# The keys' feature map of a linear-attention stage, from ScalarE and GpSimd to VectorE

**Profiler page.** How to read it: one execution, slowest core, us unless ns; L and a number is a source line. 1 busy time by engine, 2 the same in 40 slices (tenths; PEclk the granted TensorE clock), 3 DMA queues, 4 the chain that set the end, 5 groups by cost and what they waited for, 6 DMA issues and landing times. The chain is left out here.

```text
span 5624.6 us, 66525 instructions
## 1 busy us (share of the span) xinstructions
PE 4645.3 (83%) x22489; PEld 1709.6 (30%) x22489; DVE 3353.5 (60%) x4849; ACT 2575.1 (46%) x4680; POOL 1012.5 (18%) x936
## 2 busy tenths in 40 slices
PE   6949999795059999957499997678878949999889
PEld 3422222342023333223122222355543411222244
DVE  4346555335965555334688884335983359888543
ACT  2324555333003444412288885334432327888733
POOL 0000000000006778810000000035760000000000
PEclk8969999897579999967699998888988969999989
DMA  1010000000000000000100000020000010000000
GB/s 57 19 60 32 30 30 21 13 19 0 0 7 3 3 5 5 4 26 0 55 24 27 29 24 3 28 68 15 1 1 15 15 50 24 31 24 25 9 19 19
DMA packets 43296, 118.22 MB, mean 21 GB/s; under 512 B 13768, under 2 KB 14792, under 8 KB 41960
## 3 DMA queue, kind: packets, MB, share of 16 engines
q1 hardware_dynamic: 40432, 113.17, 5.9%
q0 software_dynamic: 2560, 1.19, 0.1%
HBM read 89.61 MB, written 19.01 MB: 19 GB/s over the span
## 5 line engine op out<-in xcount | busy, mean ns | idle before, releaser
L857 DVE TENSOR_REDUCE 45_heads_mx<-45_heads_mps 128x1 f32<-128x1024 f32 x512 | 602.6, 1220 | 83.7 <-PE 45_heads_mps L736 82.5
L857 DVE TENSOR_REDUCE 72_heads_mx<-72_heads_mps 128x1 f32<-128x1024 f32 x512 | 602.7, 1220 | 83.6 <-PE 72_heads_mps L736 82.4
L831 ACT ACTIVATE 45_heads_p<-45_heads_sps 128x512 f32<-128x512 f32 x1024 | 553.5, 597 | 111.2 <-PE 45_heads_sps L757 107.7
L831 ACT ACTIVATE 72_heads_p<-72_heads_sps 128x512 f32<-128x512 f32 x1024 | 553.5, 597 | 111.2 <-PE 72_heads_sps L757 107.7
L857 DVE TENSOR_REDUCE 9_heads_mx<-9_heads_mps 128x1 f32<-128x1024 f32 (+7 forms) x384 | 332.9, 909 | 242.1 <-PE 9_heads_mps L739 236.3
L1687 ACT ACTIVATE 30_latent_heads_p<-30_latent_heads_ring 128x512 f32<-128x512 f32 x512 | 277.7, 596 | 385.7 <-PE 30_latent_heads_ring L1606 374.4
L1705 DVE TENSOR_REDUCE 30_latent_heads_mx<-30_latent_heads_ring 128x1 f32<-128x512 f32 x512 | 323.1, 687 | 199.8 <-PE 30_latent_heads_ring L1586 199.8
L831 ACT ACTIVATE 9_heads_p<-9_heads_sps 128x512 f32<-128x512 f32 (+3 forms) x640 | 314.6, 534 | 231.4 <-PE 9_heads_sps L760 124.9
L757 PE MATMUL 72_heads_sps<-72_heads_qs,72_heads_ks 123*128 123x512 bf16 x1024 | 310.8, 385 | 5.2 <-ACT 72_heads_p L831 5.2
L757 PE MATMUL 45_heads_sps<-45_heads_qs,45_heads_ks 123*128 123x512 bf16 x1024 | 310.6, 385 | 5.2 <-ACT 45_heads_p L831 5.2
L1562 POOL TENSOR_TENSOR 30_latent_heads_psum<-30_latent_heads_psum,30_latent_heads_p 128x1024 f32<-128x1024 f32 x112 | 263.1, 2349 | 87.7 <-ACT 30_latent_heads_p L1687 87.7
(11 more groups left out here) (907 smaller groups left out, 7447.1 us busy)
## 6 DMA issues: line engine op xcount, KB each, us to landing
56_local_heads_qs<-scratch_q_parts SPq DMA_DIRECT2D x48, 96.0 KB
56_local_heads_ks<-scratch_k_parts SPq DMA_DIRECT2D x48, 96.0 KB
4_experts_wbuf<-in_L0f_experts SPq DMA_DIRECT2D x8, 514.0 KB
12_experts_wbuf<-in_L0f_experts SPq DMA_DIRECT2D x8, 514.0 KB
66_experts_wbuf<-in_L3f_experts SPq DMA_DIRECT2D x8, 514.0 KB
75_experts_wbuf<-in_L3f_experts SPq DMA_DIRECT2D x8, 514.0 KB
9_heads_qs<-scratch_q_parts SPq DMA_DIRECT2D x32, 96.0 KB
9_heads_ks<-scratch_k_parts SPq DMA_DIRECT2D x32, 96.0 KB
```

The lines of the kernel that those rows point to most:

```text
L831: act.activation(pslot[x % PS][:, 0:CW - off], sps[e % SB][:, 0:CW - off], ACT.Exp, scale=SCALE / 2).then_inc(ex_done, 1)
L857: dve.tensor_reduce(mx[h % 2][:, i, half:half + 1], mps[x % 2][:, 0:w], AX.X, ALU.max).then_inc(mx_taken, 1)
```

**Starting point.**

- median of 3 runs: 5626.35 us (5620.15 to 5629.92)
- profiled execution, its own time: 5626.35 us
- its span in the trace: 5624.6 us
- PE busy over the span: 4645.3 us (83%)
- DVE busy: 3353.5 us (60%)
- ACT busy: 2575.1 us (46%)
- POOL busy: 1012.5 us (18%)
- granted TensorE clock, mean: 0.892

**Computes.**

```python
def _phi(x):
    return jax.nn.elu(x) + 1.0
def chunked_causal_linear_attention(q, k, v, chunk=128):
    qp, kp = (_phi(q), _phi(k))
    ...
        kv_scan = cumsum(einsum('bhcd,bhce->bhcde', kc, vc), axis=2)
        out = einsum(qc, s_kv) + einsum('bhcd,bhcde->bhce', qc, kv_scan)
        norm = sum(qc * s_k) + sum(qc * cumsum(kc, axis=2))
        out = out / maximum(norm, 1e-6)
...
glob = chunked_causal_linear_attention(q, k, v)
for lvl in range(4):
    glob = glob + softmax(haar_scale)[lvl] * chunked_causal_linear_attention(q, k_lvl, v_lvl)
```

**Modification.** For each pair, VectorE adds -1 to the exponential (a tensor_scalar) and then forms (e + 1) + r (a scalar_tensor_tensor); the two rounding activations on ScalarE and the addition on GpSimd go. VectorE does the first three pairs before step 0, and afterwards one pair at the end of every even step. The waits on `fixed_in` in the stage are replaced by one wait on the engine that issues the transfer, ahead of the stage `global_in`. Two constant columns go.

```diff
@@ linear_levels, TensorE
                 for p in range(LEAD // 2):
                     keys_values(p)
-                pe.wait_ge(fixed_in, 16)
                 prefix(0)
@@ ScalarE, key_halves
                     act.activation(e[p % 2][:], e[p % 2][:], ACT.Exp, scale=-1.0).then_inc(exp_ready, 1)
-                    act.wait_ge(exp_ready, p + 1)
-                    act.activation(e[p % 2][:], e[p % 2][:], ACT.Identity, bias=g.W["minus_one"]).then_inc(rounded, 1)
-                    act.wait_ge(rounded, 2 * p + 1)
-                    act.activation(e[p % 2][:], e[p % 2][:], ACT.Identity, bias=g.W["plus_one"]).then_inc(rounded, 1)
@@ VectorE
+                def keys(p):
+                    dve.wait_ge(exp_ready, p + 1)
+                    dve.tensor_scalar(e[p % 2][:], e[p % 2][:], -1.0, None, ALU.add).then_inc(rounded, 1)
+                    dve.wait_ge(rounded, p + 1)
+                    dve.wait_ge(r_ready, p + 1)
+                    if p >= RING:
+                        dve.wait_ge(den_ready, 2 * (p - RING) + 2)
+                        dve.wait_ge(state_summed, carried(2 * (p - RING) + 1) + (0 if (2 * (p - RING) + 1) % NT == NT - 1 else 1))
+                    dve.scalar_tensor_tensor(ktok[p % RING][:], e[p % 2][:], 1.0, r[p % 2][:], ALU.add, ALU.add).then_inc(k_ready, 1)
...
-                dve.wait_ge(fixed_in, 16)
+                for p in range(LEAD // 2):
+                    keys(p)
                 for n in range(STEPS + 3):
...
                     if n < STEPS:
                         keys_times_queries(n)
+                    if n % 2 == 0 and n + LEAD < STEPS:
+                        keys((n + LEAD) // 2)
@@ GpSimd
-                def keys(p):
-                    pool.wait_ge(rounded, 2 * p + 2)
-                    pool.wait_ge(r_ready, p + 1)
-                    if p >= RING:
-                        pool.wait_ge(den_ready, 2 * (p - RING) + 2)
-                        pool.wait_ge(state_summed, carried(2 * (p - RING) + 1) + (0 if (2 * (p - RING) + 1) % NT == NT - 1 else 1))
-                    pool.tensor_tensor(ktok[p % RING][:], e[p % 2][:], r[p % 2][:], ALU.add).then_inc(k_ready, 1)
...
-                for p in range(2):
-                    keys(p)
                 for n in range(STEPS):
                     products(n)
-                    if n % 2 and n + 3 < STEPS:
-                        keys((n + 3) // 2)
@@ hale_attention
                     sp.dma_start(fixed[:], g.big["hale_fixed"]).then_inc(fixed_in, 16)
+                    sp.wait_ge(fixed_in, 16)
@@ shape_constants
-    c["plus_one"], c["minus_one"] = np.ones((P, 1)), -np.ones((P, 1))
```

More of the change, by code:

```diff
@@ L2073, in _, with linear_levels @@
                     dve.tensor_copy(Wc[:, 2 * b + 1:2 * b + 3, :].rearrange("p l x -> p (l x)"), nps[b][:]).then_inc(w_copied, 1)
-def linear_levels(g, qp, qtok, ntok, Wc, w, tri, means, own_head, fixed_in, glob):
+def linear_levels(g, qp, qtok, ntok, Wc, w, tri, means, own_head, glob):
     nc, nT = g.nc, g.nT
@@ L2426, in _ @@
                     sp.dma_start(fixed[:], g.big["hale_fixed"]).then_inc(fixed_in, 16)
+                    sp.wait_ge(fixed_in, 16)
             global_inputs(g, qp, qtok, ntok, Wc, w)
-            linear_levels(g, qp, qtok, ntok, Wc, w, tri, means, own_head, fixed_in, glob_tok)
+            linear_levels(g, qp, qtok, ntok, Wc, w, tri, means, own_head, glob_tok)
             glob, hidden, alpha = ntok, qp, qtok
```

**After the run.** Change in run time: +0.95%.

| | before | after |
|---|---|---|
| median | 5628.14 us | 5681.6 us |
| range | 5620.15 to 5630.1 us (4 runs) | 5679.38 to 5686.02 us (4 runs) |
| span of the profiled execution | 5624.6 us | 5678.3 us |
| stage, from VectorE's last copy in `global_in` to its last reciprocal | 344.0 us | 398.4 us |

The kernel after is slower: the ratio is 1.0095, with a 95% interval of 1.0082 to 1.0107, or 53.5 us. The stage alone is 54.4 us longer (3866.01 to 4264.40 us against 3864.83 to 4208.87 us), so the loss lies in it.

The account below looks back on a forecast made before the run. VectorE was taken to bound the linear-attention stage (busy 296.7 of 333 us). 26 us of instructions plus 68 us of waits, less about 10 us of filled idle time, gave 84 us: 5712 us, range 5672 to 5752 us.

Parts of the forecast that it names:

- the two new instructions, 40 pairs: VectorE, linear-attention stage: 0.25 and 0.4 us estimated for 256 columns, 0.65 us a pair, 26 us in all.
- waiting for the exponential, pairs without an inversion ahead: End of some 19 even steps: in-order VectorE asks for ScalarE's exponential 1.9 us before it ends.
- waiting for the exponential, pairs behind an inversion: Other half of the even steps: VectorE already delayed, exponential done, so no wait, only the pair's 0.65 us.
- the new tensor_scalar waiting out a GpSimd product: Some 19 pairs: SBUF-to-SBUF tensor_scalar doesn't run beside a GpSimd product, 1.7 us more of waiting each.
- idle time in the steps that fills up: VectorE in the linear-attention stage: added work and waits fill present idle time, taking about 10 us off.
- The start: GpSimd's first product no longer waits behind the second pair's keys, about 3 us back; fixed-matrices wait costs about as much.
- The granted clock: TensorE idles more, and a lower granted clock may add a little; no size given.
- The way to the other side: GpSimd's keys and their waits pace the products; VectorE's waits overlap idle time; stage gains 20 us, 5606 us; faster: 0.03.

**Why the prediction was right, and where its terms missed.**

The prediction was 5712 us, 84 us more than before; the kernel took 5681.6 us, 53.5 us more. (Added to the 5626.35 us of the kernel before that it started from, its 84 us give 5710 us; the 2 us change nothing.) The direction, the stage and the main mechanism held, and the size was too large. That the time still fell into the range of 5672 to 5752 us is partly luck: two effects that the prediction put at nothing, 19.8 us of waiting and 37.5 us given back, have opposite signs.

**The main cause is that VectorE, in order, waits for an exponential of ScalarE's that isn't ready.** The change puts a pair's keys right behind the step in which TensorE and ScalarE have only begun that pair. VectorE then stands idle for 61.3 us in 36 places. With the keys moved one step later in VectorE's list and nothing else changed, the wait fell to 7.6 us and the kernel took 5636.81 us: 44.8 of the 53.5 us came back. The later place also spared most of the new tensor_scalars a wait for GpSimd and let other instructions meet its products, so the 44.8 us belong to the place in the list as a whole. The about 10 us that stay go with 46.6 us of moved work (18.2 + 28.4 us); which part of it they are was not isolated.

The terms, as predicted and as VectorE's groups and instances in the stage show them. The inversion in it is what VectorE does every fourth step for the denominators of four tiles: a tensor_scalar, a reciprocal and, in four of the five calls, a second tensor_scalar.

| term | predicted | measured |
|---|---|---|
| the two new instructions, 40 pairs | 26 us | 40 x (0.29 + 0.43) = 28.8 us |
| waiting for the exponential, pairs without an inversion ahead | 19 x 1.9 = 36 us | 34.5 us in 20 pairs |
| waiting for the exponential, pairs behind an inversion | 0 | 19.8 us in 13 of 17 pairs |
| the new tensor_scalar waiting out a GpSimd product | 19 x 1.7 = 32 us | 25.0 us in the 20 pairs, 3.0 us in the 17 |
| idle time in the steps that fills up | -10 us | 25.5 - 12.8 = -12.7 us |
| the inversion's tensor_scalars | not foreseen | 14.3 - 51.8 = -37.5 us |
| the three pairs at the start: waits for the exponential and for a product, less idle time that fills up | 0, with the wait for the fixed matrices | 6.9 + 2.4 - 14.5 = -5.2 us, without it |
| sum | 84 us | 55.7 us (the stage grew by 54.4 us) |

- *Costs of the instructions.* They were scaled from twins of 512 columns and came out within 3 us.
- *The wait for the exponential in half of the pairs.* For the pairs without an inversion ahead the size was right, 34.5 us against 36. For the others this step failed. The prediction said that behind an inversion VectorE comes late enough to find the exponential done, which it read from the inversions of before: they took 3.5 us in the mean (1.34 + 0.55 + 1.56). In the kernel after they took 1.3 us (0.47 + 0.55 + 0.30), and VectorE waited for the exponential in 13 of these 17 pairs, 19.8 us in all. In the four without a wait the inversion had taken 1.6 to 2.3 us, which fits.
- *The tensor_scalar and GpSimd's product.* Its size was about right: 17 of the 20 instances without an inversion ahead took 1.55 to 1.81 us, against 0.29 us alone. What it costs the kernel is less sure. With the exponential kept in PSUM, the two new lines took 34.2 us in place of 59.0, and the time fell by 8 us between the medians (2 us by the ratios, within their intervals): the rest came back as waits for the exponential, for TensorE's running sum of the keys and in the inversion. As that edit adds waits of its own for TensorE and ScalarE, the price of this term alone stays open.
- *What was missed: a price already being paid.* Before the change the inversion's two tensor_scalars took 1.34 and 1.56 us in the mean, on 64 columns, as they met GpSimd's products; after it 0.47 and 0.30 us. By the kernel's semaphores each pause of VectorE holds up the product that GpSimd needs before it can update the state handed to the next tile. GpSimd's idle time ahead of that update rose from 66.9 to 143.9 us (first line before, second after), and the inversion mostly found no product running. With the keys one step later, and VectorE's pauses in the steps gone, the two tensor_scalars took 34.9 us again, 20.6 us more, which fits. How the alignment comes about step by step was read from timelines and not isolated.

```profile
L2336 POOL TENSOR_TENSOR 59_linear_state<-59_linear_state,59_linear_own 128x144 f32<-128x144 f32 x70 | 34.5, 492 | 66.9 <-PE 59_linear_tps L2144 32.4 <-issue 19.7 <-PE 59_linear_ips L2160 14.8
L2336 POOL TENSOR_TENSOR 59_linear_state<-59_linear_state,59_linear_own 128x144 f32<-128x144 f32 x70 | 34.5, 492 | 143.9 <-PE 59_linear_ips L2160 90.1 <-issue 45.6 <-PE 59_linear_tps L2144 7.5
```

- *Are those waits on the path?* Yes, in the kernel before: without the inversion's second tensor_scalar, which leaves four of the five calls' results without their weights and spares VectorE 24.9 us, it took 46.9 us less. TensorE waited 24.3 us in place of 49.1 us for VectorE there, and its granted clock rose from 0.89 to 0.96. So time given back in these lines can shorten the kernel, and without the 37.5 us the loss may have come near the 84 us of the prediction or above it. That is an inference: what the lines are worth in the kernel after wasn't tried.
- *The start.* The prediction let two effects of about 3 us cancel, GpSimd's earlier first product and the wait for the fixed matrices. The wait costs 2.4 us (VectorE's idle time at the start of `global_in`, the stage ahead, is 4.68 us against 2.26 us). GpSimd's first product starts 3.5 us earlier, and from VectorE's last copy in `global_in` to its first product with the queries it is 13.2 us, against 16.1 us, so 2.9 us came back. The two about cancel. The lines are VectorE's first product with the queries, before and after:

```profile
3880.95 1.23 DVE L2241 TENSOR_TENSOR 59_linear_terms<-59_linear_tps,57_hale_global_qtok 128x1024 f32<-128x1024 f32 x1 [14.83 <-PE 59_linear_tps L2144]
3879.25 1.22 DVE L2246 TENSOR_TENSOR 59_linear_terms<-59_linear_tps,57_hale_global_qtok 128x1024 f32<-128x1024 f32 x1 [0.31 <-PE 59_linear_tps L2144]
```

- *The granted clock.* The prediction thought that it may fall and add a little. TensorE did idle more, 107 us of the stage's 398 against 62 of 344, but its mean granted clock over the stage was 0.91, against 0.89 before, and the prefix sums took 157.2 us against 170.1.
- *The way to the other side.* The prediction's rival was that the keys in GpSimd's list pace the stage. They didn't: GpSimd lost these 29.1 us of work and got only longer idle times, and even with the keys one step later in VectorE's list the kernel was no faster than before.

Why does a VectorE instruction wait for GpSimd at all? The runs showed: a tensor_scalar from SBUF to SBUF (0.29 us alone, up to 1.81 us), and equally a scalar_tensor_tensor with both inputs in SBUF (0.41 us alone, 1.93 us beside a product), while the reduce of 1296 columns kept its 1.49 us, and a tensor_scalar from PSUM to PSUM and a scalar_tensor_tensor with one of its inputs in PSUM stayed at 0.42 to 0.43 us throughout. The Trainium skill, in "SBUF — State Buffer", section "Who interferes with whom", says that a VectorE instruction with two SBUF inputs contends with a GpSimd instruction that reads SBUF, that tensor_scalar does so in its two-port mode, and that tensor_reduce never does on trn2. The traces agree with the waits and with the reduce; which mode the tensor_scalar ran in they don't show. The same section says that the second to start is blocked until the first has finished: here the tensor_scalar of 1.79 us, which began 0.3 us after a product, ended 0.15 us after it.

**What to carry to other kernels.**

When work moves to an engine that runs in order, look up when its input is ready at the very place where it is inserted: one step later in the list can be worth more than the instruction costs (44.8 us here, against 29 us of work). Read each short instruction's time against its fastest instance: the inversion's second tensor_scalar took 1.56 us in the mean and 0.25 us at its fastest, and the difference was a wait for a GpSimd product, counted as busy time, which a change of rhythm removed and another brought back. And a wait that is removed can turn up as another or draw others away with it, so its sum in the trace is neither the gain nor a bound of it: taking 24.8 us of busy time off VectorE gave 8 us at most in one kernel, where the edit had a price of its own, and taking off 24.9 us gave 46.9 us in another.

**What the runs showed of the hardware that was not expected.**

The first theory held only the tensor_scalar to be blocked by GpSimd. In the kernel before, scalar_tensor_tensors with both inputs in SBUF in place of the inversion's two tensor_scalars left the waits as they were (1370 and 1561 ns in the mean, against 1343 and 1558 ns). Of the edits tried, only operands in PSUM took such a wait away, at the new lines of the keys (34.2 us in place of 59.0).

With a shorter VectorE list TensorE's granted clock was higher too. In the kernel before, behind an inversion, TensorE had waited 3.33 us, and its next prefix then ran at half speed, at a granted clock of 0.50 from 4168 to 4172 us:

```profile
4168.05 0.85 PE L2165 MATMUL 59_linear_kps<-59_linear_v,59_linear_ktok 128*128 128x144 f32 x2 [3.33 <-DVE 59_linear_terms L2247]
...
4168.69 3.62 PE L2144 MATMUL 59_linear_tps<-59_linear_prod,57_hale_global_fixed 128*128 128x512 f32 x4
```

The same four matmuls took 1.88 us elsewhere in this stage, a ratio of 1.9, close to that of the clock's two levels, 2.4 and 1.2 GHz. After another wait of 2.87 us they took 1.88 us, so not each such wait is followed by the lower level:

```profile
4008.54 0.51 PE L2165 MATMUL 59_linear_kps<-59_linear_v,59_linear_ktok 128*128 128x144 f32 x2 [2.87 <-DVE 59_linear_terms L2247]
4008.89 1.88 PE L2144 MATMUL 59_linear_tps<-59_linear_prod,57_hale_global_fixed 128*128 128x512 f32 x4
```

Of the 14 waits of this kind that were longer than 2 us, 11 were followed by a prefix of 3.0 to 3.6 us and three by one of 1.9 us. Without the second tensor_scalar of the inversion one such wait was left, and the mean granted clock was 0.96 in place of 0.89, which goes with the gain of 46.9 us for 24.9 us of VectorE's time: TensorE waited 24.8 us less for VectorE and was busy 21.2 us less in the stage. What the higher clock alone is worth was not isolated.
